# A convolution and wavelet-mixing kernel: input and output in chunk layout, filling matmuls, sums by TensorE, and transfers moved between stores

**Trace summary.** How to read it: one execution, slowest core, us unless ns; L and a number is a source line. 1 busy time by engine, 2 the same in 40 slices (tenths; PEclk the granted TensorE clock), 3 DMA queues, 4 the chain that set the end, 5 groups by cost and what they waited for, 6 DMA issues and landing times.

```text
span 473.5 us, 19482 instructions; the slowest of 8 cores (466.0 to 473.5 us)
## 1 busy us (share of the span) xinstructions
PE 420.7 (89%) x8788; PEld 377.4 (80%) x8788; DVE 326.9 (69%) x553; ACT 265.2 (56%) x371; POOL 180.3 (38%) x171
## 2 busy tenths in 40 slices
PE   0189998789999899999799999979999999999996
PEld 0189998667779896778799999767768998777896
DVE  1698777678887767786675434677897767787443
ACT  1196634568866566885232333457885555788321
POOL 1017999165533325452111545204561212444000
PEclk9999999799999999999899999889999999999999
DMA  7958873000000768003877400000000112000022
GB/s 194 298 130 176 183 180 103 4 14 12 5 6 20 173 150 188 11 5 103 176 181 164 97 1 3 3 7 3 4 3 6 43 48 55 3 4 4 20 52 69
DMA packets 44760, 34.35 MB, mean 73 GB/s; under 512 B 36719, under 2 KB 40578, under 8 KB 44674
## 3 DMA queue, kind: packets, MB, share of 16 engines
q1 hardware_dynamic: 43374, 31.45, 28.7%
q10 hardware_dynamic: 1304, 1.66, 1.5%
HBM read 13.07 MB, written 6.42 MB: 41 GB/s over the span
## 4 chain that ended last, share of the span: by engine, by line
PE 55%; DVE 15%; ACT 10%; POOL 7%; SPq 4%; issue 3%; DMA 1%; ACTq 0%; DVEq 0%; POOLq 0%
PE PS L596 9%; PE PS L748 7%; PE PS L771 7%; POOL R L1563 7%; DVE zr L1331 4%; DVE Y L1163 4%; ACT Y L1029 4%; PE PS L733 4%; PE PS L705 4%; PE PS L603 3%; PE PS L637 3%; PE PS L742 3%; PE PS L698 3%; DVE R L1339 2%; PE PS L639 2%
## 5 line engine op out<-in xcount | busy, mean ns | idle before, releaser
L1563 POOL TENSOR_TENSOR R<-zr,R 128x672 f16<-128x672 f32 x52 | 76.1, 1464 | 82.6 <-DVE R L1339 82.6
L1163 DVE TENSOR_TENSOR Y<-PS,Y 128x768 f16<-128x768 f32 x56 | 53.6, 957 | 25.6 <-ACT Y L1029 25.4
L1331 DVE SCALAR_TENSOR_TENSOR zr<-PS,scol,zr 128x336 f16<-128x336 f32 x112 | 57.8, 559 | 7.4 <-ACT zr L1014 7.0
L1163 DVE TENSOR_TENSOR I<-PS,I 112x896 f16<-112x896 f32 x32 | 34.9, 1091 | 40.3 <-ACT I L1042 40.2
L596 PE MATMUL PS<-w,xs 128*128 128x192 f16 (+2 forms) x840 | 60.4, 230 | 1.5 <-DVE w L1249 1.5
L1042 ACT CAST I<-PS 112x896 f16<-112x896 f32 x32 | 29.0, 906 | 56.7 <-PE PS L748 56.7
L596 PEld LDWEIGHTS PS<-w,xs 128*128 128x128 f16 x840 | 58.3, 98 | 2.3 <-issue 1.6
L680 PE MATMUL PS<-zr,m1w 64*128 64x336 f16 x672 | 58.0, 304 | 1.9 <-DVE zr L1331 0.7
L1029 ACT CAST Y<-PS 128x768 f16<-128x768 f32 x56 | 44.8, 799 | 21.5 <-PE PS L705 20.8
L748 PE MATMUL PS<-k_ihh,Y 128*128 128x112 f16 x768 | 52.3, 213 | 2.2 <-issue 2.2
L1022 ACT ACTIVATE zr<-PS,k_b 128x672 f32<-128x672 f32 x56 | 46.1, 823 | 10.8 <-PE PS L680 4.4
(11 more groups left out here) (143 smaller groups left out, 965.3 us busy)
## 6 DMA issues: line engine op xcount, KB each, us to landing
xc<-in_x SPq DMA_DIRECT2D x28, 224.0 KB, 4.1
out<-O SPq DMA_DIRECT2D x32, 196.0 KB, 2.4
xs<-xring SPq DMA_DIRECT2D x28, 114.0 KB, 3.4
T<-xs SPq DMA_DIRECT2D x10, 228.0 KB, 4.0
zr<-in_cw SPq DMA_DIRECT2D x2, 864.0 KB, 10.0
xp<-xring SPq DMA_DIRECT2D x28, 57.0 KB, 2.5
T<-xring SPq DMA_DIRECT2D x12, 114.0 KB, 2.6
xp<-xs SPq DMA_DIRECT2D x10, 114.0 KB, 4.3
```

Of the source, the lines that this page charges most:

```text
L1163: return v.tensor_tensor(o, a, b_, op)
L1331: v.scalar_tensor_tensor(Z[:, slot, 1, j, :], PS[:, banks + j, 0:ZW], scol[:, p:p + 1], Z[:, slot, 0, j, :], ALU.mult, ALU.subtract).then_ ...
L1563: v.tensor_tensor(bands(slot, 1), rt[:, slot, :, :, :], bands(slot, 0), ALU.subtract).then_inc(S["r_lo"], 1)
```

**Timings so far.**

| | before |
|---|---|
| median of 3 runs (lowest, highest) | 472.8 us (472.01, 474.97) |
| the profiled execution: its own time | 475.3 us |
| its span, slowest core (core 6) | 473.5 us |
| spans of cores 0 to 7 | 471.5, 467.3, 469.5, 466.4, 467.7, 466.0, 473.5, 466.0 us |
| busy on core 6: TensorE, its weight loads | 420.7 us (89%), 377.4 us (80%) |
| VectorE, ScalarE, GpSimd | 326.9 us (69%), 265.2 us (56%), 180.3 us (38%) |
| chain that ended last, by engine | PE 55%, DVE 15%, ACT 10%, POOL 7%, SP queue 4% |
| DMA packets under 512 B, of all | 36719 of 44760 |
| mean granted TensorE clock, core 6 and core 7 | 0.980, 0.998 |

**Reference program.**

```python
def _conv(x, conv_w, att_w1, att_w2):                 # layer 0
    pooled = jnp.mean(x, axis=(2, 3))
    h = jax.nn.relu(pooled @ att_w1.T)
    aw = jax.nn.softmax(h @ att_w2.T, axis=1)         # weights of 4 experts
    out = conv_general_dilated(x, conv_w.reshape(K * O, I, 3, 3), (1, 1), [(1, 1), (1, 1)])
    return jnp.einsum('bkohw,bk->bohw', out.reshape(B, K, O, H, W), aw)

def _svt(x, w1, w2, b1, b2):                          # layer 1
    yl, yh = _dtcwt_fwd(x)     # 13- and 19-tap filters along rows and columns, 6 complex bands
    # xr, xi: the bands, channels in 4 blocks of 16; mult is a 16 x 16 product per block
    r1 = relu(mult(xr, w1[0]) - mult(xi, w1[1]) + b1[0])
    i1 = relu(mult(xr, w1[1]) + mult(xi, w1[0]) + b1[1])
    r2 = mult(r1, w2[0]) - mult(i1, w2[1]) + b2[0]
    i2 = mult(r1, w2[1]) + mult(i1, w2[0]) + b2[1]
    return _dtcwt_inv(yl, pack(r2, i2))

x = x + _conv(_gn(x), ...)     # _gn: mean and variance over 2 channels x 112 x 112
x = x + _svt(_gn(x), ...)
```

**Patch.**

- Input and output are held in another order in memory, made by the host. An image comes as 7 chunks, each a contiguous block with both halves of the rows on 128 partitions, so a chunk is one transfer and no longer two. The first image's 7 chunks are all issued from the sync queue; before, five transfers of each half went through the sync queue and through ScalarE's. A store writes 1792 contiguous bytes from each partition where it wrote four pieces of 448.
- For the first normalisation the group product releases VectorE after its first matmul pair; the third column is copied later. ScalarE starts once the shift is there.
- The per-bank sums of the convolution each have a place of their own and are added by 14 matmuls; before, GpSimd added each to a running sum.
- Matmuls whose results are not used (`keep_warm`, `warm`) are put between the convolution and the mixing stage (8, 16, 5, 5 and 20 per image), after the second unit's first residual (10), and around the first bank (90 in place of 64, and 22 more).
- The transfers that shift the next image's first chunks were issued all six ahead of the first store of the second unit; now one goes ahead of it and one after each of the next five.
- The mean rows of the first unit all go through the sync queue. The bias rows of the first image are made in quarters between the column steps (ScalarE) and the mixing groups (GpSimd). Some low-pass products move behind the column steps.

```diff
         lt = sb("lt", [H, RG, H], fp32)
         RP = sb("RP", [H, 2, PC // 2, H], fp16)
+        bias = RP[0:64].rearrange("p a g h -> p (a g h)").bitcast(fp32).rearrange("p (g h) -> p g h", h=H)
+
         Iw = sb("I", [W, 2, 4 * EG * H + SPILL], fp16)
         bias_parts = Iw[0:64, 0, 0:4 * EG * H].rearrange("p (g h) -> p g h", h=H)
         I = Iw[:, :, 0:4 * EG * H].rearrange("p s (a c l h) -> p s a c l h", a=2, c=EG, l=2)
         gst = sb("gst", [128, 2, C // 2], fp32)
         gcol = sb("gcol", [128, 8, UNITS], fp32)
-        bank_sum = sb("bank_sum", [W, 2, C], fp32)
-        acc_sum = sb("acc_sum", [W, C], fp32)
-        hb = bank_sum[0:HID].rearrange("p s c -> p (s c)")
+        more_sums = sb("more_sums", [W, NCONV // 2, C], fp32)
+        hb = wc[0:HID, 0:128]
...
         RP_STEPS = (9, 11)
-
-
-        AHEAD, HI_AHEAD, WARM = 3, 6, 64
...
         def next_steps(e):
             return range(2 * e + 1 + (e > 3), 2 * e + 3 + (e >= 3))
+
+
+        def bank_sum(kk):
+            if kk < NCONV // 2:
+                return lt[:].rearrange("p g h -> p (g h)")[:, kk * C:(kk + 1) * C]
+            return more_sums[:, kk - NCONV // 2, :]
         def bank_rows(b, kk):
         def _(sp):
             def load_chunk(n, q):
-                for f in range(2):
-                    c0 = (q % NCH) * CK
-                    sp.dma_start(xc[64 * f:64 * f + 64, q % 2, :],
-                                 xin[bass.ds(n, 1), f, :, c0:c0 + CK].rearrange("a c n -> (a c) n"))\
-                      .then_inc(xc_in[q % 2], 16)
+                sp.dma_start(xc[:, q % 2, :], xin[n, q % NCH]).then_inc(xc_in[q % 2], 16)
             def first_loads_of(n, nn):
                 def store(e):
                     sp.wait_ge(S["o_ready"], u * NE + e + 1)
-                    sp.dma_start(outv[bass.ds(n, 1), :, e * EG + p * PC:(e + 1) * EG + p * PC, :].rearrange("a h c w -> (a h) c w"),
-                                 O[:, e % 2, :, :]).then_inc(o_out[e % 2], 16)
-
-
-                def first_chunks_shifted():
-                    for slot in range(2):
-
-                        sp.wait_ge(xs_in[slot], 128 * ((nn - 1) * XS_CHUNKS[slot] + SPLIT // 2))
-                    for f in range(2):
-                        r0 = 1 + f * HALF
-                        shifted(r0 - 1 if f == 0 else r0, r0 + SPLIT * CH, xq_in)
-                    shifted(H + 1, H + 2, xq_in)
+                    sp.dma_start(out[n, p * NE + e], O[:, e % 2, :, :]).then_inc(o_out[e % 2], 16)
+
+
+                def first_chunks_shifted(e):
+                    r0 = (1, 1 + HALF, H + 1)[e // 2]
+                    r1 = r0 + SPLIT * CH if e < 4 else H + 2
+                    if e < 2:
+                        r0 = 0
+                    a, b = r0 * WP, r1 * WP if r1 < H + 2 else XS_SIZE
+                    if e % 2 == 0:
+                        sp.dma_start(xq[0:64, a:b], xsw[0:64, a:b]).then_inc(xq_in, 16)
+                    else:
+                        a = max(a, 1)
+                        sp.dma_start(xq[64:128, a - 1:b - 1], xsw[0:64, a:b]).then_inc(xq_in, 16)
                 if p == 1 and more:
                     sp.wait_ge(S["s2_done"], (u + 1) * NG)
-                    first_chunks_shifted()
+                    for slot in range(2):
+                        sp.wait_ge(xs_in[slot], 128 * ((nn - 1) * XS_CHUNKS[slot] + SPLIT // 2))
+                    first_chunks_shifted(0)
                 store(0)
                 for e in range(1, NE):
                     store(e)
+                    if p == 1 and more and e < 6:
+                        first_chunks_shifted(e)
                     if p == 1 and e == NE - 2 and nn + 1 < IMAGES:
                         first_loads_of(nn + 1, nn + 1)
                     q = p * SPLIT + (e - 1) // 2
                 sp.sem_inc(o_out[s], 16)
-            for j, (q0, q1) in enumerate(X0_LOADS):
-                sp.dma_start(x0[0:64, q0 * CK:q1 * CK], xin[0, 0, :, q0 * CK:q1 * CK]).then_inc(x0_in[j], 16)
+            for q in range(NCH):
+                sp.dma_start(x0[:, q * CK:(q + 1) * CK], xin[0, q]).then_inc(x0_in[q], 16)
             sp.dma_start(k["stat"][:], A["stat"]).then_inc(S["stats_in"], 16)
             for name in attention_loads:
                 sp.dma_start(k[name][:], A[name]).then_inc(S["attention_in"], 16)
...
             def group_moments(nn):
                 pe.wait_ge(S["a_chain"], nn * A_LINKS + A_MOMENTS)
-                mm(PS[:, 5, 0:2], k["selg"][:], sm[:, 0:2], start=True, stop=True)
-                mm(PS[:, 5, 2:3], k["selc"][:], sm[:, 0:1], start=True, stop=True).then_inc(S["groups"], 1)
+                mm(PS[:, 5, 0:2], k["selg"][:], sm[:, 0:2], start=True, stop=True).then_inc(S["groups"], 1)
+                mm(PS[:, 5 if nn else 1, 2:3], k["selc"][:], sm[:, 0:1], start=True, stop=True).then_inc(S["groups"], 1)
             def attention_hidden(nn):
                     i = mm(o[:, lo * C:(hi + 1) * C], xpw[:, bass.ds((kk * (ROWS // 2) + m) * WP + 2, LW)],
                            wpair[:, t0:t0 + hi - lo + 1, :], start=False, stop=(m == ROWS // 2), skip_group_check=True)
                 i.then_inc(S["conv_done"], 1)
+
+
+            def keep_warm(n, bank):
+                for _ in range(n):
+                    mm(PS[0:W, bank, 0:W], k["colf"][:, 0:W], k["colf"][:, 0:W], start=True, stop=True, skip_group_check=True)
             def column_high(p, s, bank):
                 cols_residual(u, p, 0)
                 if p == 0:
                     column_step(u + 1, 1, 0, NEXT_BANKS[0], 0)
+                else:
+                    keep_warm(10, NEXT_BANKS[0])
             def inverse(u, p, small, small_read, next_image=None):
...
+                        warm(22)
                         pe.wait_ge(S["a_chain"], A_LINKS)
                     for j, (g0, g1) in enumerate(STACK_UNITS):
                         if g0 == last_block or (kk == 0 and g0 == 0):
...
-            for _ in range(WARM):
-                mm(PS[0:W, 0, 0:W], xs[:, 0, 0:W], xs[:, 0, 0:W], start=True, stop=True)
+            warm(WARM)
             first_image_bank(0)
...
                 pe.wait_ge(S["m0_diag"], b + 1)
                 mm(PS[:, 5, 0:C], ones32[0:C, :], m0d[:], start=True, stop=True)
+                keep_warm(8, 0)
                 pe.wait_ge(S["x1_last"], b + 1)
                 pe.wait_ge(S["x1_lo"], (b + 1) * NCONV - 1)
                 pe.wait_ge(S["x1_sum"], (b + 1) * NCONV - 1)
                 pe.wait_ge(S["x1_lo"], (b + 1) * NCONV)
                 for s in range(4):
                     column_low(0, s, S1_BANKS[s])
+                keep_warm(16, 0)
                 for s in range(4, 6):
                     column_step(u0, 0, s, S1_BANKS[s % 4], 4)
+                pe.wait_ge(S["x1_sum"], (b + 1) * NCONV)
+                for kk in range(NCONV):
+                    mm(PS[0:C, 1, 0:1], bank_sum(kk), ones32[:, 0:1], start=(kk == 0), stop=(kk == NCONV - 1),
+                       skip_group_check=True)
                 pe.wait_ge(S["acc_done"], (b + 1) * NCONV)
-                mm(PS[0:C, 1, 0:1], acc_sum[:], ones32[:, 0:1], start=True, stop=True, skip_group_check=True)
                 for r in range(ROWS):
                     i = mm(PS[0:C, 1, 1:2], acc[:, r * C:(r + 1) * C], ones32[:, 0:1], start=(r == 0), stop=(r == ROWS - 1),
                            skip_group_check=True)
                 i.then_inc(S["sums_done"], 1)
+                keep_warm(5, 0)
                 for s in range(6, 8):
                     column_step(u0, 0, s, S1_BANKS[s % 4], 4)
                 pe.wait_ge(S["g_chain"], b * G_LINKS + G_SUMS)
                            skip_group_check=True)
                 mm(PS[0:3, 1, C:2 * C], mean_column[:, 0:3], k["selg"][0:C, 0:C], start=True, stop=True, skip_group_check=True)\
                     .then_inc(S["group_sums"], 1)
+                keep_warm(5, 0)
                 for s in range(8, NS1):
                     column_step(u0, 0, s, S1_BANKS[s % 4], 4)
+                keep_warm(20, 0)
                 def scale_row():
...
                 copy(xs[hi, 1 + g * ROWS:1 + (g + 1) * ROWS, 1:1 + W],
                      x0[hi, q * CK:(q + 1) * CK].rearrange("p (r w) -> p r w", r=CH)).then_inc(S["block_hi"], 1)
-            for j, (q0, q1) in enumerate(X0_LOADS):
-                act.dma_start(x0[64:128, q0 * CK:q1 * CK], xin[0, 1, :, q0 * CK:q1 * CK]).then_inc(x0_in[j], 16)
             act.wait_ge(S["stats_in"], 16)
             nc.scalar.activation(sm[:, 28:32], k["half"][:].to_broadcast([128, NEXP]), ACT.Exp)
             act.wait_ge(S["pads"], 1)
-            act.wait_ge(S["a_chain"], A_POOLED)
+            act.wait_ge(S["a_chain"], A_SHIFT)
...
                         conv(b, kk, kk % 2, True, kk == NCONV - 1)
                 u0, u1 = b * UNITS, b * UNITS + 1
                 for s in range(NS1):
-                    if s == NS1 - 4:
-                        act.wait_ge(S["g_chain"], b * G_LINKS + G_MEANS)
```

(102 more changed lines are left out.)

**Predicted.** TensorE was taken to bound most stages, so its waits and slow clock counted. Terms 2.5 + 0.5 - 0.7 + 5 + 3 + 0.5 = 10.8 us took 472.8 to 462.0 us, between 456.0 and 469.0.

**Outcome.** Change in run time: +3.6%.

| | before | after |
|---|---|---|
| median of 4 runs (lowest, highest) | 473.79 us (472.01, 474.97) | 490.2 us (488.88, 491.82) |
| ratio, 95% interval | | 1.0355 (1.0305 to 1.0405) |
| span of the profiled execution, slowest core | 473.5 us | 489.0 us |
| spans of the eight cores | 466.0 to 473.5 us | 480.3 to 489.0 us |
| mean granted clock, by core | 0.980 to 0.998 | 0.964 to 0.979 |

A forecast was written before the change was run, and what follows sets the result against it.

The forecast's parts named there:

- The column stages: After each convolution: wide matmuls go from 0.39 us (half clock) to 0.26, less 14 sum products (1.75 us) and fillers; 1.5 us net per image.
- At full clock VectorE was to pace these stages: Column stages: once TensorE's matmuls run at full clock, VectorE sets the pace instead; no size of its own.
- The filling matmuls were counted as the cure: Column stages: full clock expected with fillers in place, their own time set against the gain; within the 1.5 us net per image.
- ScalarE was to give back about 2 us: First image, before mixing: ScalarE loses 1.99 us of issuing and a 1.69 us copy; about 2 us come back.
- The shift transfers: Near 230 us six transfers hold the queue before the first store; one per store returns about 3 us on the slowest core.
- The stall that the spread transfers were to remove: Near 230 us TensorE stands 2.18 us while the six shift transfers delay the first store to 230.75; within the 3 us.
- the long ones: Cores 0, 2 and 6 span 2 to 7 us more than the others, named alongside the shift transfers' 3 us.
- The start: Image first in one queue: last statistics end near 15.5 us instead of 18.1, gaining 2.5 us, plus 0.5 for the earlier variance.
- The fillers inside the first bank: First convolution: the 22 filling matmuls inside its first bank give about 0.7 us back, a cost against the start's gain.
- The end: End of the kernel: contiguous stores give 0.5 us.
- The strongest way to a slower kernel: Clock falls behind 44 narrow products instead of 18: 3 to 4 us cost per image, ending near 476; slower at 0.04.

**Why the prediction was wrong.**

The kernel went from 473.8 to 490.2 us, where 462.0 had been forecast. The main cause is two parts of the change that each hold up TensorE: the 14 one-column sum products in the column stage (10.9 us: with them back on GpSimd and nothing else altered the kernel took 479.3 us) and the shift transfers spread over the stores (9.6 us: with them back ahead of the first store it took 480.6 us). With both back it took 470.1 us.

- **The column stages, forecast to gain 1.5 us net per image, lost 5.7 and 3.0.** This is one step that failed. The prediction priced the added products by the rate of those already there, 1.75 us, and that was about right (28 passes, 1.65 us). Its sum then took full clock for granted in the rest of the stage. It had the warning in its own rows: behind the narrow passes (one column wide) that the kernel had before, a wide matmul took 0.39 us, and 0.26 later in the stage. The change made that stretch 44 passes long where it had been 18, and put ordinary work behind it. The profile after shows TensorE busy for all of the 18.0 us of the second stage and a clock of 0.81 in it; in the first stage the median core had 10.1 us at half clock, where five of eight had none before. That the stretch does it, and not the work, is shown by the kernel that kept every product but issued 12 of the 14 between the convolution's banks: its column stages took 14.4 and 14.2 us instead of 19.9 and 18.0 on the slowest core, at a clock of 1.00. (As a whole it still took 488.2 us, since each product costs 0.31 us between banks and the convolutions grew.) The Trainium skill, "TensorE: Matmul & The Clock Gate", section "What's actually happening", has the clock at one of two levels depending on how busy the engine has recently been. The two levels agree with these traces. The busy share that a profile prints does not foretell the level: it was 100% while the clock fell.
- **At full clock VectorE was to pace these stages.** With fillers in them it does not: with the sums on GpSimd and the clock at 1.00, TensorE was busy for 13.86 of 14.30 us and VectorE for 11.78. So the stages had no room for the added products, even at full clock.
- **The filling matmuls were counted as the cure.** They were not enough beside the long stretch: without them the stages took 19.2 and 18.6 us, with them 19.9 and 18.0. With sums and transfers put back, the kernel took 470.1 us with them and 470.1 without.
- **ScalarE was to give back about 2 us before the first mixing stage.** It gave back about 0.2: from the first row product to the first of the second block products the median core took 6.01 us before and 5.79 after. The first image's two units did get 2.1 us shorter once sums and transfers were put back (156.4 instead of 158.5 us), by something that the prediction gave no term: a wait of 1.3 us of TensorE for VectorE in the first unit's inverse stage, on every core before, is gone. The low-pass products moved there are the likely reason, which no run tried alone.
- **The shift transfers, forecast to return 3 us, cost 8 in their stage.** This is the other step that failed. The prediction looked at the front of the queue, where the transfers held up the first store, and at a stall of 2.18 us on TensorE. It did not ask when the last transfer of the six would be issued and who waits for it. The last went out at 264.5 us instead of 228.4 (on the slowest core of each kernel), behind six stores and the stack transfers of two chunks, and the second image's first bank waited 6.1 to 8.2 us for it on every core. The clock was low after the wait, so that bank took 3.64 us for its main products instead of 2.16. With the six transfers ahead of the first store again, no core waited there and the stage fell from 166.5 to 157.6 us. The Trainium skill, "DMA: Bandwidth & Descriptors", section "Anatomy of one DMA — SWDGE (gpsimd) path", says of transfers that GpSimd issues that a semaphore wait takes place on the issuing sequencer before dispatch. Here the sync engine issues them, and the trace agrees for it: a transfer placed behind a store was issued only after that store, though its own data were ready when the first of the six went out.
- **The stall that the spread transfers were to remove was misread.** On core 0 of the kernel before, the queue was idle for over 4 us before its first store, and TensorE stood for 1.56 us all the same. After the change three cores still stood for 0.9 to 1.8 us. Nor did the transfers make cores 0, 2 and 6 the long ones: core 2 had a second convolution of 48.6 us (45.4 in the median), core 6 column stages of 17.1 and 16.5 us (14.2 and 15.0), and only about 2 us of the excess of cores 0 and 6 lay in the units. What the stall is stays open.
- **The start was right in kind, with a smaller size.** Forecast were 3.0 us; the first convolution begins 1.7 us earlier in the median (28.1 against 29.8 us). The last statistics ended at 16.7 us, not 15.5, as chunks land every 1.5 us. The fillers inside the first bank were to give back 0.7 us, and the first convolution is 0.8 longer in the median; part of that is waits for VectorE's bank sums, as with the sums on GpSimd it is 45.2 us, as before, fillers included.
- **The end was right in sign.** From the second mixing stage to the last matmul the kernel takes 154.9 us instead of 155.3, against 0.5 forecast. That the contiguous stores do it was not tried alone.
- **The strongest way to a slower kernel was named and priced too low.** The prediction had the clock falling in spite of the fillers, behind 44 narrow products where 18 had been, but with 3 to 4 us per image, and gave a slower kernel a chance of 4%. It came true at 5.7 and 3.0 us, and the end near 476 us left out the transfers altogether.
- **What held the gain of the rest down.** With the two costly parts and the fillers put back, seven cores spanned 460.6 to 464.6 us, but the slowest 468.7, and the slowest core is the metric. In all kernels with the new start some cores, not always the same, wait in the first convolution for the transfer of its row pairs: 2.4 to 2.8 us on three cores of the changed kernel, where no wait was above 0.6 before. A stretch at half clock follows on these three, and on core 5, the slowest of the changed kernel, the convolution took 50.3 us, where the five cores that did not wait took 46.0 to 46.1. Putting back sums, transfers or fillers did not remove these waits, so they belong to the rest of the change. Which part brings them about was not tried, and stays open.

**What to carry to other kernels.**

Price an added instruction not only by its own time but by what it does to the clock of those behind it: look at the rows right after the existing instructions of its kind, and if matmuls are slower there, adding more of the same costs more than their sum. When transfers are moved back in a queue to let others pass, follow the last one of them: write down when it will be issued, behind which semaphore waits, and which instruction needs it. A queue that is idle early and full late is a reason to issue early, even if it holds up a store.

**What was not expected of the hardware.**

- 44 passes of one column in a row, 2.65 us of TensorE at 100% busy, were followed by 6.8 us at half clock (a clock of 0.81 over 18.0 us) although the matmuls behind them came without a gap. With 20 such passes in the same place, the same fillers around them and the other 24 spread over the convolution, the clock stayed at 1.00 on all eight cores in the first image's stage and on six in the second's.
- A small product of two passes costs 0.12 us in a row of its like (14 in 1.65 us), and 0.31 us when it stands alone between two banks of wide products, which then follow each other at 3.41 us instead of 3.10.
